# A graph layer's hand-over to its neighbour search: row factors stored as rows, later loads and six subtractions moved

### What is the reference?

```python
def _lap_mul(A, x):
    d = 1.0 / jnp.sqrt(jnp.sum(A, axis=-1))
    return d[:, None] * (A @ (d[:, None] * x))
z = leaky_relu(_lap_mul(A, x) @ W1 + b1, 0.1)            # A: 8192 x 8192, x: 8192 x 128
sq = jnp.sum(z * z, axis=-1)
d2 = jnp.maximum(sq[:, None] + sq[None, :] - 2.0 * (z @ z.T), 0.0)
S = jnp.exp(-jnp.sqrt(d2 + 1e-10) / 2.0)
S = S where it is among the 4 largest of its row, else 0
y = _lap_mul(S + A, x) @ W2 + b2
out = layernorm(x + y)
```

### What was edited?

The row factors are turned on TensorE in two pieces (six row blocks, then two), copied to a scratch tile by VectorE, and stored from there with one row of 512 bytes for each partition; the first store is issued a tile earlier. The load of x and of the second layer's first four quarters moves behind the wait for z's stores and behind the first two loads of the search. The subtractions that make the low parts of z's first six blocks move from VectorE to GpSimd.

```diff
--- before.py
+++ after.py
@@ -162,6 +162,9 @@
         b2r = ztmp[0:1, 0:D]
         zsq = part[:, 1, :]

+        D_ROWS = (0, 6), (6, NS)
+        d_turned = [ztmp[0:(hi - lo) * BS, (t + 1) * P:(t + 2) * P] for t, (lo, hi) in enumerate(D_ROWS)]
+


         quarter = nc.alloc_sbuf_tensor_at("quarter", [P, 4 * RING + 1, 2, SB], F32, offset=ring_at)
@@ -236,6 +239,8 @@
         rn_ready = sem("rn_ready")
         d_ready = sem("d_ready")
         y_ready = sem("y_ready")
+        d_turned_done = sem("d_turned_done")
+        d_turned_kept = sem("d_turned_kept")
         d_stored = sem("d_stored")
         d_in = [sem(f"d_in{t}") for t in range(3)]
         z_step = sem("z_step")
@@ -289,6 +294,7 @@
         passed = sem("passed")

         Z_OPS, F_OPS, LN_OPS = 4, 5, 6
+        Z_POOL = NS - 2
         PARTS_ALL = 4 * sum(LOADS[n][3] == PARTS for n in PRODUCTS)
         above = [(i, j) for i in range(NS) for j in range(i + 1, NS)]

@@ -366,11 +372,11 @@

-            def store_d(lo, hi):
-                sp.wait_ge(d_ready, hi)
-                sp.dma_start(d_dram.rearrange("i (b p) -> p i b", p=P)[:, lo:hi, :],
-                             dn[:, lo * BS:hi * BS].rearrange("p (i b) -> p i b", b=BS),
-                             allow_slow_non_contiguous=True).then_inc(d_stored, 16)
+            def store_d(t):
+                lo, hi = D_ROWS[t]
+                sp.wait_ge(d_turned_kept, t + 1)
+                sp.dma_start(d_dram.rearrange("i (b p) -> (i b) p", p=P)[lo * BS:hi * BS, :], d_turned[t]
+                             ).then_inc(d_stored, 16)

             def load_d(f):

@@ -385,12 +391,13 @@

             for n, (row, col, how, _) in enumerate(LOADS):
                 f = n - (len(LOADS) - NS)
+                if f == 0:
+                    store_d(0)
                 if f == 1:
-                    store_d(0, 6)
                     for t in range(3):
                         load_d(t)
                 if f == 3:
-                    store_d(6, NS)
+                    store_d(1)
                 if f > 3:
                     load_d(f - 1)
                 tile = an[above.index((row, col))] if how in "va" else at[row * NS + col]
@@ -402,8 +409,8 @@
             load_d(NS - 1)

             sp.wait_ge(parts_used, PARTS_ALL)
-            sp.wait_ge(z_step, (NS - 1) * Z_OPS + 2)
-            sp.dma_start(x_again, xt).then_inc(x_back, 16)
+            sp.wait_ge(z_stored, 16 * NS)
+            sp.wait_ge(z_step, Z_OPS * NS)

             def load_second(v):

@@ -415,11 +422,6 @@
                 sp.dma_start(quarter[:, RAW2[place], :, :],
                              at[v // 4, :, v % 4 * 2:v % 4 * 2 + 2, :]).then_inc(raw2_in[place], 16)

-            for v in range(4):
-                load_second(v)
-
-            sp.wait_ge(z_stored, 16 * NS)
-            sp.wait_ge(z_step, Z_OPS * NS)
             z_nodes = z_dram.rearrange("(b p) (t d) -> b (p t) d", p=HP, t=2)

             def load_zi(b, q):
@@ -428,6 +430,9 @@

             for q in range(2):
                 load_zi(q, q)
+            sp.dma_start(x_again, xt).then_inc(x_back, 16)
+            for v in range(4):
+                load_second(v)
             with sp.Fori(1, NB // 2) as g:
                 for q in range(2):
                     sp.wait_ge(diff_done, g * 2 + (q - 1))
@@ -488,6 +493,14 @@
                             mm = pe.matmul(ps[:, SMALL, b:b + 1], sums[i][:, b * P:(b + 1) * P], ones[:, 0:1],
                                            start=True, stop=True)
                         mm.then_inc(rnat_done, 1)
+                        if i == D_ROWS[0][1]:
+                            turn_d(0)
+
+            def turn_d(t):
+                lo, hi = D_ROWS[t]
+                pe.wait_ge(d_ready, hi)
+                pe.transpose(ps[0:(hi - lo) * BS, SMALL + 1, 0:P], dn[:, lo * BS:hi * BS], ident[:, :]
+                             ).then_inc(d_turned_done, 1)

             def product(g, n):
                 col = LOADS[n][1]
@@ -569,6 +582,7 @@
                     pe.wait_ge(zt_kept, f)
                 else:
                     pe.wait_ge(rn_ready, NS)
+                    pe.wait_ge(d_turned_kept, 2)
                 for b in range(BS):
                     mm = pe.transpose(ps[:, SMALL + b // HB, (b % HB) * P:(b % HB + 1) * P],
                                       U[:, (f * BS + b) * P:(f * BS + b + 1) * P], ident[:, :])
@@ -606,6 +620,8 @@
                 def between(k):
                     if f > 1 and k in (1, 2):
                         take_off(f - 2, k - 1)
+                if f == 1:
+                    turn_d(1)
                 if f < NS:
                     product_of_parts(TAIL + f, PRODUCTS[TAIL + f], between)
                 else:
@@ -884,6 +900,11 @@
                     dve.wait_ge(summed, summed_after(n, k, "t") - 2 + b)
                     dve.tensor_tensor(sums[row], sums[row], quarter[:, place, b, :], ALU.add).then_inc(summed, 1)

+            def keep_turned_d(t):
+                dve.wait_ge(d_turned_done, t + 1)
+                dve.tensor_copy(d_turned[t], ps[0:(D_ROWS[t][1] - D_ROWS[t][0]) * BS, SMALL + 1, 0:P]
+                                ).then_inc(d_turned_kept, 1)
+
             def row_sums(i):

                 cols = slice(i * BS, (i + 1) * BS)
@@ -934,6 +955,8 @@
                 for i, before in SUMS.items():
                     if before == q:
                         row_sums(i)
+                        if i == D_ROWS[0][1]:
+                            keep_turned_d(0)
                 for i, before in SCALED.items():
                     if before == q:
                         scale_weights(i)
@@ -969,6 +992,8 @@
             def finish(f):

                 u = U[:, f * SB:(f + 1) * SB]
+                if f == 0:
+                    keep_turned_d(1)
                 multiplied(dve, PRODUCTS[TAIL + f])
                 dve.wait_ge(added, TAIL)
                 dve.tensor_tensor(u, u, banks(TAIL + f), ALU.add).then_inc(z_step, 1)
@@ -985,6 +1010,7 @@
                 cols = slice(f * SB, (f + 1) * SB)
                 dve.wait_ge(z_hi_ready, f + 1)
                 dve.wait_ge(zt_done, f + 1)
+                dve.wait_ge(z_lo_ready, f)
                 dve.wait_ge(zsq_ready, f + 1)
                 dve.tensor_tensor(z_lo[:, cols], U[:, cols], z_hi[:, cols].bitcast(F32), ALU.subtract
                                   ).then_inc(z_lo_ready, 1)
@@ -993,12 +1019,10 @@
                 for k in range(4):
                     due(4 * n + k)
                     second_of_quarter(n, k)
-                    if k == 0 and f > 3:
-                        second_of_z(f - 4)
                     if k == 2 and f:
                         finish(f - 1)
             finish(NS - 1)
-            for f in range(NS - 4, NS):
+            for f in range(Z_POOL, NS):
                 second_of_z(f)

             dve.wait_ge(sq_done, NS)
@@ -1244,6 +1268,14 @@
                 cols = slice(i * BS, (i + 1) * BS)
                 pool.wait_ge(rn_ready, i + 1)
                 pool.tensor_tensor(dn[:, cols], rn[:, cols], mhalf[:, 0:BS], ALU.pow).then_inc(d_ready, 1)
+
+            for f in range(Z_POOL):
+                cols = slice(f * SB, (f + 1) * SB)
+                pool.wait_ge(z_hi_ready, f + 1)
+                pool.wait_ge(zt_done, f + 1)
+                pool.wait_ge(zsq_ready, f + 1)
+                pool.tensor_tensor(z_lo[:, cols], U[:, cols], z_hi[:, cols].bitcast(F32), ALU.subtract
+                                   ).then_inc(z_lo_ready, 1)

             def double(b, q):
                 for t, v in enumerate((z_hi, z_lo)):
```

### What did one profiled run look like?

The page is one execution under the profiler, slowest core; times in us unless marked ns, Lnnn a source line. Parts: engine busy times, 40 slices in busy tenths (PEclk is TensorE's granted clock), DMA queues, the critical chain, the costliest instruction groups (busy, mean ns, idle before and its releaser), DMA issues.

```text
span 2889.8 us, 32987 instructions
## 1 busy us (share of the span) xinstructions
PE 2601.1 (90%) x10210; PEld 1737.3 (60%) x10210; DVE 2415.8 (84%) x2156; ACT 1504.9 (52%) x2764; POOL 1129.6 (39%) x751
## 2 busy tenths in 40 slices
PE   2579899998999587999999999999869999999997
PEld 2234344455667464666666666666558778787786
DVE  6556656568899583999999999999968999999998
ACT  1333232235455473444444444444457778887786
POOL 0000000000000000444444444444449888898986
PEclk7799999999999798999999999999979999999999
DMA  9999999999999873111111111111179999999996
GB/s 403 422 422 421 421 421 421 418 374 403 396 380 330 245 263 134 41 40 41 39 39 38 40 41 41 40 41 41 64 245 396 372 384 406 403 409 383 383 406 261
DMA packets 165324, 756.38 MB, mean 262 GB/s; under 512 B 28529, under 2 KB 69618, under 8 KB 82930
## 3 DMA queue, kind: packets, MB, share of 16 engines
q1 hardware_dynamic: 136434, 700.66, 61.4%
q0 software_dynamic: 20480, 50.36, 5.5%
q10 hardware_dynamic: 8320, 4.19, 0.5%
HBM read 742.52 MB, written 12.62 MB: 261 GB/s over the span
## 4 chain that ended last, share of the span: by engine, by line
PE 54%; DMA 21%; DVE 9%; issue 6%; POOL 6%; ACT 4%; SPq 0%; ACTq 0%; POOLq 0%; DVEq 0%
PE ps L629 24%; DMA quarter<-at 10%; DMA quarter<-an 9%; PE ps L631 8%; PE ps L502 7%; PE ps L524 7%; PE ps L548 5%; DVE quarter_part L1103 4%; POOL diag L1289 3%; POOL ystage L1289 2%; ACT quarter_part L795 1%; DVE U L1178 1%; DMA z_dram<-part 1%; DVE part L885 1%; DMA d_dram<-dn 1%
## 5 line engine op out<-in xcount | busy, mean ns | idle before, releaser
L629 PE MATMUL ps<-z_hi,zst 128*128 128x512 f32 x2048 | 878.4, 487 | 2.5 <-DVEq L1010 2.5
L548 PE MATMUL ps<-quarter_part,q_hi 128*128 128x512 f32 x2048 | 640.1, 394 | 27.0 <-DVE quarter_part L1103 21.1
L1103 DVE TENSOR_TENSOR quarter_part<-quarter,quarter_part 128x2048 fp32r<-128x2048 f32 x256 | 598.7, 2378 | 42.5 <-ACT quarter_part L795 30.7
L502 PE MATMUL ps<-quarter,Y 128*128 128x512 f32 x1216 | 544.9, 610 | 44.4 <-DMA quarter<-at 40.8
L769 ACT ACTIVATE ystage<-ps 128x512 f32<-128x512 f32 x512 | 304.6, 595 | 505.6 <-PE ps L631 469.4
L795 ACT ACTIVATE quarter_part<-quarter 128x2048 fp32r<-128x2048 f32 x256 | 489.3, 1918 | 137.9 <-DMA quarter<-at 101.5
L548 PEld LDWEIGHTS ps<-quarter_part,q_hi 128*128 128x128 f32 x2048 | 385.6, 190 | 116.6 <-issue 27.0
L502 PEld LDWEIGHTS ps<-quarter,Y 128*128 128x128 f32 x1216 | 236.7, 196 | 345.2 <-issue 339.0
L629 PEld LDWEIGHTS ps<-z_hi,zst 128*128 128x128 f32 x2048 | 398.6, 195 | 49.1 <-DVEq L1010 3.4
L629 PE MATMUL ps<-z_lo,zst 128*128 128x512 f32 x1024 | 402.4, 393 | 0.0
L548 PE MATMUL ps<-quarter_part,q_lo 128*128 128x512 f32 x1024 | 402.2, 393 | 0.0
(11 more groups left out here) (126 smaller groups left out, 2725.2 us busy)
## 6 DMA issues: line engine op xcount, KB each, us to landing
quarter<-at SPq DMA_DIRECT2D x528, 1024.0 KB, 9.1
quarter<-an SPq DMA_DIRECT2D x112, 1024.0 KB, 22.7
U<-xt SPq DMA_DIRECT2D x2, 2048.0 KB, 9.7
z_dram<-part ACTq DMA_DIRECT2D x8, 512.0 KB, 10.8
Y<-xt SPq DMA_DIRECT2D x1, 4096.0 KB, 12.6
ztmp<-z_dram SPq DMA_DIRECT2D x64, 64.0 KB, 1.8
q_dram<-Y SPq DMA_DIRECT2D x8, 512.0 KB, 4.1
U<-x SPq DMA_DIRECT2D x8, 512.0 KB, 9.9
```

Source lines behind the costliest of these rows:

```text
L502: mm = pe.matmul(ps[:, pair + c, :], Y[:, col * BS + 2 * k + b, :], quarter[:, PLACES[4 * n + k], b, c * CH:(c + 1) * CH], start=(k + b == ...
L548: mm = pe.matmul(ps[:, pair + c, :], w[:, j * BS + 2 * k + b, :], quarter_part[:, a, b, c * CH:(c + 1) * CH], start=(j + k + b == 0 and a ...
L629: pe.matmul(ps[:, pair + c, :], zst[:, q % 2, w, :], v[:, cols], start=(t == 0), stop=False)
L1103: dve.tensor_tensor(quarter_part[:, LO2[v % len(LO2)], :, :], quarter[:, RAW2[v % len(RAW2)], :, :], quarter_part[:, HI2[v % len(HI2)], :, ...
```

### How fast was the old version?

| | us |
|---|---|
| median of 3 runs | 2887.49 |
| lowest, highest | 2883.04, 2894.92 |
| profiled execution, its time | 2891.63 |
| profiled execution, its span | 2889.8 |
| busy in the span: TensorE | 2601.1 (90%) |
| busy in the span: VectorE | 2415.8 (84%) |
| busy in the span: ScalarE | 1504.9 (52%) |
| busy in the span: GpSimd | 1129.6 (39%) |
| mean granted clock of TensorE | 0.952 |

### What was expected?

Loads were taken to bound the kernel at the end of the first layer, with TensorE waiting for late quarters of the adjacency matrix. Gains of 26.6 + 12 = 38.6 us took 2887.5 to 2849 us, range 2836 to 2864.

### Did it help?

New time over old: 0.9867, so faster.

The changed kernel takes 2850.26 us (median; 2842.04 to 2859.31, 4 runs), the one before 2889.01 us over 4 runs beside it: a ratio of 0.9867, 95% interval 0.9826 to 0.9908.

What follows compares the result with a forecast made beforehand.

Steps and rivals of the forecast that it cites:

- The factors' stores: End of first layer: row stores and earlier quarters remove TensorE's idle times of 19.4 and 10.2 us, 3 staying; gain 26.6 us.
- The loads behind z's stores: Before the search: with 8 MB of loads behind it, z's seventh store falls from 22.7 to 10.8 us; gain about 12 us.
- the forecast's upper bound: Moving the loads behind z's seventh store gains at most ScalarE's 13.6 us of idle time before the last block's copy.
- The subtractions: Moved to GpSimd for z: VectorE isn't in the chain at that place, so nothing gained.
- The way to the other side: Search and tail: loads stall the search, GpSimd costs some 12 us, factors' gain mostly lost; near 2893 us; slower 0.03.
- the sum: Whole kernel: 26.6 us from the factors' stores plus 12 from the moved loads, 38.6 us in all.

### Why was the prediction right?

**The outcome and its cause.** The change made the kernel faster by 1.33% (2889.01 to 2850.26 us; 0.9 to 1.7% by the interval), nearly the forecast 2849 us. The main cause is the stores of the row factors: as 8192 pieces of 4 bytes they kept the matrix quarters away from TensorE for 19.4 and 10.2 us, and as 64 rows they leave 2.6 and 0.5 us. With both stores put back in their old form and place, the search started 33.5 us later and the ratio to the kernel before went from 0.9867 to 0.9945 (0.9925 to 0.9965). The second cause is the place of 8 MB of loads, worth about 14 us up to the search.

**The factors' stores, forecast 26.6 us, measured 28.6 us.** The forecast took both idle times and left 3 us for the factors' loads that must still go in front; 2.58 us stayed, and 0.49 of the second idle time. The rest of the difference is speed: in the kernel before, a quarter's twelve matmuls took 4.77 us just behind the second idle time and 2.7 to 2.8 in later blocks. The granted clock is a mean over the two levels of 1.2 and 2.4 GHz (0.5 and 1): over 945 to 965 us it was 0.58 before, with TensorE busy for 0.64 us of the 20, and over 966 to 1000 us 0.85; now it is 0.91 and 1.00. The second store was not put back by itself, but the second idle time goes with its form: it is 10.20 to 12.51 us in the three traces that write it in pieces, and 0.49 to 0.51 in the five that write it in rows, even where the first store still goes in pieces.

**Why these stores were dear.** The forecast named two reasons, that SyncE waits for the landing and that small pieces share the loads' way, and didn't weigh them. The runs do. The first store's pieces issued a tile earlier, so that SyncE's wait for the landing shrinks from 20 us to 2, still cost 11.8 us: for about 10 us the DMA engines were busy and moved at most 2 GB/s, wherever the store stood. Its rows issued late, with the wait kept, cost 3.2 us. So the sharing was the larger reason; each figure is from one trace. The Trainium skill (DMA: Bandwidth & Descriptors, Rules for kernel authors) says that a strided last dimension becomes one descriptor per element; the trace agrees, with 8128 packets fewer when 8192 elements became 64 rows.

**The loads behind z's stores, forecast 12 us, measured 13.8 us.** The mechanism held: with the loads back in front the seventh store took 23.56 us, ScalarE idled 14.51 us, and the search came 14.2 us later. The mis-sized term was the store's own time, taken from the median of z's eight stores, 10.8 us before. Four of those went out just behind a 512 KB load of factors; the seventh has none ahead of it, and in the changed kernel every store of z lands within 3.7 us. So all 13.6 us of idle time went, as the forecast's upper bound allowed. Made alone in the kernel before, this part gave a ratio of 0.9947 (0.9926 to 0.9968), so it reaches the end. The changed kernel with only the loads put back doesn't show that: its ratio of 0.9869 can't be told from 0.9867.

**The subtractions, forecast nothing.** Put back on VectorE, they moved the search by 0.7 us, with blocks 17.2 us apart either way. By the times (0.9836, 0.9806 to 0.9865, against 0.9867) a small cost of GpSimd's share is neither shown nor excluded.

**The way to the other side** was that the moved loads stall the search, that GpSimd's subtractions hold up VectorE or the last block by some 12 us, and that later loads make up for what the stores cost. The last falls with the 33.5 us above. The subtractions did hold up VectorE's multiplications, by 2.2 us in a block, but the blocks still followed every 17.2 us. And the loads don't stall the search. By stretch, the changed kernel's first 76.31 us of search (columns: TensorE, weight loads, VectorE, ScalarE and GpSimd busy, clock, DMA share, GB/s):

```profile
1081.15:1157.46 76.31, 76.31 (x317) 48.15 (x323) 61.17 (x69) 30.29 (x88) 21.73 (x23) 0.98 0.35 135
```

TensorE is busy throughout, as it was before, while the DMA moves 135 GB/s instead of 25. From the first score matmul to the last the search took 948.9 us, and 950.0 before.

**Where sum and time part.** The trace shows 42.4 us won up to the search, the sum said 38.6, and the times say 38.8. In the profiled execution 6.5 us are lost behind the search's start (1766.1 to 1772.6 us). As the search is not longer, they lie in the second layer: from the first to the last of its matmuls with the matrix's parts 748.4 us passed, 740.1 before, and 730.0 to 738.8 in the five kernels that held all of the change but one piece. So the loss is not shown to be the change's; what makes this stretch vary stays open. Forecast and median meeting within 2 us is partly luck.

### What carries over to other kernels?

A small store in 4-byte pieces is not small for the loads that share its DMA engines: turn it on TensorE and write rows, before trying to hide it by issuing it earlier. When a store gates the next stage, look at what large loads were issued ahead of it and are not needed for long, and put them behind. Take a transfer's expected time from those of its kind that have the same neighbours, not from the median of all.

### What did the runs show of the hardware?

VectorE's multiplication by the factors, 128 x 1024 with both inputs in SBUF, took 3.4 us instead of 1.23 when a subtraction of GpSimd had started about 0.1 us before. The changed kernel's timeline:

```profile
981.67 2.40 POOL L1277 TENSOR_TENSOR z_lo<-U,z_hi 128x1024 fp32r<-128x1024 f32 x1 [67.27 <-ACT z_hi L765]
981.76 3.40 DVE L1002 TENSOR_TENSOR U<-U,diag 128x1024 f32<-128x1024 f32 x1
```

GpSimd ends at 984.07 us, VectorE 1.09 us later, about the multiplication's own time: it was held until GpSimd was done. All six multiplications that met a subtraction ended 1.08 or 1.09 us behind it; five took 3.40 to 3.42 us, and one that started 0.86 us behind took 2.58. The Trainium skill (SBUF — State Buffer, Who interferes with whom) says that a VectorE instruction with two SBUF inputs contends with a GpSimd instruction that reads SBUF, and that issue order decides which of two instructions blocks the other. The trace agrees, and with the subtractions on VectorE again all eight multiplications took 1.22 to 1.23 us.

The delay had a side effect: SyncE issues the next 512 KB load of factors after this multiplication, so in the changed kernel the load goes out behind ScalarE's store of z instead of about 1 us ahead of it, and the stores' median falls from 10.8 to 3.6 us (9.4 with the subtractions back on VectorE). As no store but the seventh was waited for, this earned nothing.
